# Collecting weighted messages in split halves: one 512-column matmul a tile and one-hots from one comparison

## What was changed

Each gathered row is weighted on VectorE, in place, for a whole block in one instruction (128x3584). ScalarE copies the weighted block to an f32r tile, the high part, and VectorE subtracts that from the weighted block to give the low part. High and low parts lie side by side, and one f32r matmul of 512 columns takes both. The one-hots of a block come from one comparison (128x1792) with both operands broadcast, without weights. The two halves of the PSUM tile are added by a reduction on VectorE, where ScalarE copied before. A gather buffer is used again when the low part of its block is done. One-hots, sums, results and PSUM tiles have two buffers where they had three. SyncE's loads and stores are issued in another order.

```diff
-        hot = [sb(f"hot{u}", [P, B, P]) for u in range(RING)]
+        halves = [sb(f"halves{u}", [P, B, 2, D], F32R) for u in range(SPLITS)]
+        hot = [sb(f"hot{u}", [P, B, P], F32R) for u in range(SPLITS)]
...
-                wait(pool, sum_done, i - 2)
+                wait(pool, low_got, i - RING + 1)
...
+            def one_hots(i):
+                v = i % 2
+                wide = [P, B, P]
+                wait(dve, sum_done, i - 1)
+                nc.vector.tensor_tensor(hot[v][:, :, :], iota_row[:, :].unsqueeze(1).broadcast_to(wide),
+                                        low_local[:, i, :].unsqueeze(2).broadcast_to(wide), ALU.is_equal)
...
+            def scaled(i):
+                u = i % RING
+                dve.wait_ge(msg_here[u], 16 * B * (i // RING + 1))
+                nc.vector.tensor_tensor(msg[u][:, :, :], msg[u][:, :, :],
+                                        weight[:, i, :].unsqueeze(2).broadcast_to([P, B, D]), ALU.mult
+                                        ).then_inc(scaled_got, 1)
+
+            def low_part(i):
+                u, v = i % RING, i % 2
+                dve.wait_ge(high_got, i + 1)
+                nc.vector.tensor_tensor(halves[v][:, :, 1, :], msg[u][:, :, :], halves[v][:, :, 0, :].bitcast(F32),
+                                        ALU.subtract).then_inc(low_got, 1)
+
+            def finish(i):
+                u, v = i % RING, i % 2
+                dve.wait_ge(sum_done, i + 1)
+                nc.vector.tensor_reduce(sums[v][:, :], sum_ps[v][:, :, :].rearrange("p j d -> p d j"), AX.X,
+                                        ALU.add).then_inc(sums_got, 1)
...
-                for t in range(B):
-                    last = nc.vector.tensor_scalar(hot[u][:, t, :], iota_row[:, :],
-                                                   local_flat[:, bass.ds(i * B + t, 1)],
-                                                   weight_flat[:, bass.ds(i * B + t, 1)], ALU.is_equal, ALU.mult)
...
+            for i in range(BLOCKS):
+                one_hots(i)
+                scaled(i)
+                if i > 0:
+                    finish(i - 1)
+                low_part(i)
+            finish(LAST)
...
-                nc.scalar.copy(sums[u][:, :], sum_ps[u][:, :]).then_inc(sums_got, 1)
+                act.wait_ge(scaled_got, i + 1)
+                nc.scalar.copy(halves[v][:, :, 0, :], msg[u][:, :, :]).then_inc(high_got, 1)
...
-                    last = nc.tensor.matmul(sum_ps[u][:, :], hot[u][:, t, :], msg[u][:, t, :], start=t == 0,
-                                            stop=t == B - 1 and isinstance(i, int) and i == 0)
+                    last = nc.tensor.matmul(sum_ps[v][:, :, :], hot[v][:, t, :], halves[v][:, t, :, :], start=t == 0,
+                                            stop=t == B - 1 and i == 0)
```

More of the change, by code:

```diff
@@ L1275, in sem @@
             return ctx.enter_context(nc.semaphore(name))
+        SPLITS = 2
         msg = [sb(f"msg_in{u}", [P, B, D]) for u in range(RING)]
+        halves = [sb(f"halves{u}", [P, B, 2, D], F32R) for u in range(SPLITS)]
+        hot = [sb(f"hot{u}", [P, B, P], F32R) for u in range(SPLITS)]
         x1 = [sb(f"x1_in{u}", [P, D]) for u in range(RING)]
-        hot = [sb(f"hot{u}", [P, B, P]) for u in range(RING)]
-        onward = [sb(f"onward{u}", [P, P]) for u in range(RING)]
-        sums = [sb(f"sums_c{u}", [P, D]) for u in range(RING)]
@@ L1282, in collect @@
-        result = [sb(f"result{u}", [P, D]) for u in range(RING)]
-        sum_ps = [ctx.enter_context(nc.psum_tensor(f"sum_ps_c{u}", [P, D], F32)) for u in range(RING)]
+        onward = [sb(f"onward{u}", [P, P]) for u in range(2)]
+        sums = [sb(f"sums_c{u}", [P, D]) for u in range(2)]
+        result = [sb(f"result{u}", [P, D]) for u in range(2)]
+        sum_ps = [ctx.enter_context(nc.psum_tensor(f"sum_ps_c{u}", [P, 2, D], F32)) for u in range(2)]
         msg_here = [sem(f"msg_here{u}") for u in range(RING)]
@@ L1286, in collect @@
         x1_in = [sem(f"x1_landed{u}") for u in range(RING)]
-        out_done = [sem(f"out_done{u}") for u in range(RING)]
-        hot_got, onward_got = sem("hot_got_c"), sem("onward_got")
+        out_done = [sem(f"out_done{u}") for u in range(2)]
+        scaled_got, high_got, low_got = sem("scaled_got"), sem("high_got"), sem("low_got")
         sum_done, sums_got, result_got = sem("sum_done"), sem("sums_got_c"), sem("result_got")
         block = ctx.enter_context(nc.Block())
+        LAST = BLOCKS - 1
@@ L1292, in _, with load @@
         @block.sync
         def _(sp):
-            def store(i, j, u):
-                wait(sp, result_got, i + 1)
+            firsts = {}
+            def load(i):
+                u = i % RING
+                wait(sp, result_got, i - RING + 1)
                 sp.nop(nofuse=True)
[L1297 to L1302, removed]
@@ L1304, in body @@
-            def body(j, u):
-                i, _, _ = step(j, u)
-                wait(sp, result_got, i - 2)
-                sp.nop(nofuse=True)
[L1308 to L1315, removed]
@@ L1316, in _, with store @@
-            for u in range(RING):
-                sp.wait_ge(out_done[u], 16 * len(range(u, BLOCKS, RING)))
+                firsts[i] = sp.value_load(low_base[0:1, i:i + 1], min_val=0, max_val=N - P)
+                sp.dma_start(x1[u][:, :], x1_rows[bass.ds(firsts[i], P), :]).then_inc(x1_in[u], 16)
+            def store(i):
+                u = i % 2
+                wait(sp, out_done[1 - u], 16 * ((i + 1) // 2))
+                sp.wait_ge(result_got, i + 1)
+                sp.nop(nofuse=True)
+                sp.dma_start(out[bass.ds(firsts.pop(i), P), :], result[u][:, :]).then_inc(out_done[u], 16)
@@ L1319, in _ @@
+            load(0)
+            load(1)
+            for i in range(BLOCKS):
+                if i + 2 < BLOCKS:
+                    load(i + 2)
+                store(i)
+            for u in range(2):
+                sp.wait_ge(out_done[u], 16 * len(range(u, BLOCKS, 2)))
         @block.gpsimd
         def _(pool):
-            def body(j, u):
-                i, _, _ = step(j, u)
-                wait(pool, sum_done, i - 2)
+            for i in range(BLOCKS):
+                u = i % RING
+                wait(pool, low_got, i - RING + 1)
@@ L1329, in body @@
                                                             axis=0)).then_inc(msg_here[u], 16)
-            rounds(pool, body, BLOCKS, RING)
         @block.vector
         def _(dve):
[L1335 to L1344, removed]
-                                               ALU.add).then_inc(result_got, 1)
@@ L1347, in body @@
-            def body(j, u):
-                i, _, _ = step(j, u)
-                wait(dve, sum_done, i - 2)
-                for t in range(B):
-                    last = nc.vector.tensor_scalar(hot[u][:, t, :], iota_row[:, :],
-                                                   local_flat[:, bass.ds(i * B + t, 1)],
-                                                   weight_flat[:, bass.ds(i * B + t, 1)], ALU.is_equal, ALU.mult)
[L1354 to L1359, removed]
@@ L1361, in _ @@
-            rounds(dve, body, BLOCKS, RING)
-            finish(BLOCKS - 1, (BLOCKS - 1) // RING, (BLOCKS - 1) % RING)
+            def one_hots(i):
[5 more added lines that the diff above has]
+                if i > 0:
+                    nc.vector.tensor_scalar(onward[v][:, :], iota_row[:, :], low_shift[:, i:i + 1], None,
+                                            ALU.is_equal)
@@ new lines, in finish @@
+            def finish(i):
[3 more added lines that the diff above has]
+                                        ALU.add).then_inc(sums_got, 1)
+                dve.wait_ge(x1_in[u], 16 * (i // RING + 1))
+                wait(dve, out_done[v], 16 * (i // 2))
+                dve.wait_ge(sums_got, i + 1)
+                nc.vector.scalar_tensor_tensor(result[v][:, :], sums[v][:, :], 0.0, x1[u][:, :], ALU.max,
+                                               ALU.add).then_inc(result_got, 1)
@@ L1364, in _ @@
+            for i in range(BLOCKS):
+                one_hots(i)
+                scaled(i)
+                if i > 0:
+                    finish(i - 1)
+                low_part(i)
+            finish(LAST)
         @block.scalar
         def _(act):
[L1366 to L1369, removed]
-                nc.scalar.copy(sums[u][:, :], sum_ps[u][:, :]).then_inc(sums_got, 1)
-            rounds(act, body, BLOCKS, RING)
+            for i in range(BLOCKS):
+                u, v = i % RING, i % 2
+                act.wait_ge(scaled_got, i + 1)
+                nc.scalar.copy(halves[v][:, :, 0, :], msg[u][:, :, :]).then_inc(high_got, 1)
@@ L1374, in _ @@
         @block.tensor
         def _(pe):
[L1376 to L1380, removed]
-                for t in range(B):
-                    last = nc.tensor.matmul(sum_ps[u][:, :], hot[u][:, t, :], msg[u][:, t, :], start=t == 0,
```

(10 more changed lines are left out.)

## The program it belongs to

```python
h = jnp.maximum(_layernorm(x, axis=-1), 0.0)
x = x + attention(h, src, dst)
h = jnp.maximum(_layernorm(x, axis=-1), 0.0)
all_msg = jnp.einsum('nf,rfo->rno', h, weight)       # 16 relations, 12500 nodes, 256
msg = all_msg[rel_type, src] * norm                  # norm is edge_weight1
gate = jax.nn.sigmoid(all_gate[rel_type, src])[:, None]
agg = jax.ops.segment_sum(msg * gate, dst, num_segments=12500)
x = x + jax.nn.relu(agg)
```

## Baseline

| what | value |
|---|---|
| median of 3 runs | 6540.05 us (6539.34 to 6540.74) |
| the profiled execution | 6542.56 us, span 6541.0 us |
| busy over the span | PE 73%, VectorE 56%, GpSimd 53%, ScalarE 33% |
| granted TensorE clock, mean of the span | 0.84 of full speed |
| chain that ended last | GpSimd 24%, all of it the gathers of `collect`; issue 8% |
| 5600 to 6500 us, inside `collect` | PE busy 457.74 us of 900, VectorE 218.49, ScalarE 19.37, GpSimd 681.62 |
| same stretch | granted clock 0.73, DMA engines 0.41 busy, 120 GB/s |

### One profiled run, no edit

The page is one execution under the profiler, slowest core; times in us unless marked ns, Lnnn a source line. Parts: engine busy times, 40 slices in busy tenths (PEclk is TensorE's granted clock), DMA queues, the critical chain, the costliest instruction groups (busy, mean ns, idle before and its releaser), DMA issues. The chain is left out here.

```text
span 6541.0 us, 72268 instructions
## 1 busy us (share of the span) xinstructions
PE 4742.4 (73%) x22204; PEld 3653.5 (56%) x22204; DVE 3686.8 (56%) x7463; ACT 2138.1 (33%) x5299; POOL 3497.2 (53%) x3736
## 2 busy tenths in 40 slices
PE   4664888888888888887899999994555554554555
PEld 3443566666666666665688888883444443443444
DVE  4554899999999999998444444442222222222222
ACT  2332444444444444443555555550000000000000
POOL 1122766666666766674000000006777777777776
PEclk8776888888888888888899999997777777777777
DMA  6233766666666666664444444444444444444443
GB/s 99 110 112 93 209 197 195 198 196 197 195 199 195 198 196 197 196 197 142 178 191 191 189 190 189 191 189 126 119 121 120 119 120 120 120 119 121 120 119 109
DMA packets 430886, 1043.50 MB, mean 160 GB/s; under 512 B 135536, under 2 KB 228120, under 8 KB 405416
## 3 DMA queue, kind: packets, MB, share of 16 engines
q0 software_dynamic: 237248, 726.98, 38.1%
q1 hardware_dynamic: 132464, 308.49, 12.5%
q10 hardware_dynamic: 60792, 3.40, 1.1%
HBM read 743.19 MB, written 295.32 MB: 159 GB/s over the span
## 5 line engine op out<-in xcount | busy, mean ns | idle before, releaser
L618 POOL DMA_INDIRECT kvg<-kv_rows,src_idx x1666 | 1695.1, 1017 | 755.4 <-issue 500.4
L1326 POOL DMA_INDIRECT msg_in<-msg_rows,msg_idx x1666 | 1584.0, 951 | 556.4 <-issue 507.2
L1382 PE MATMUL sum_ps_c<-msg_in,hot 128*128 128x256 f32 x3332 | 1016.2, 478 | 1041.6 <-DMA msg_in<-msg_rows,msg_idx 1041.6
L1382 PEld LDWEIGHTS sum_ps_c<-msg_in,hot 128*128 128x128 f32 x3332 | 813.1, 248 | 1244.7 <-issue 1086.0
L1344 DVE SCALAR_TENSOR_TENSOR result<-sums_c,x_in 128x256 f32<-128x256 f32 x119 | 50.6, 425 | 1594.4 <-ACT sums_c L1370 1594.4
L871 PE MATMUL qe_ps<-q_win,onehotT 128*128 128x256 bf16 x4998 | 836.0, 337 | 6.9 <-DVE kvg L640 6.9
L646 DVE TENSOR_REDUCE score<-kvg 128x112 f32<-128x3584 f32 x119 | 786.0, 6605 | 0.0
L882 PE MATMUL sum_ps<-kvg,onehot 128*128 128x264 f32 x3332 | 765.4, 387 | 3.5 <-DVE kvg L715 3.5
L1370 ACT COPY sums_c<-sum_ps_c 128x256 f32<-128x256 f32 x119 | 44.3, 372 | 2065.3 <-PE sum_ps_c L1388 2031.1
L871 PEld LDWEIGHTS qe_ps<-q_win,onehotT 128*128 128x128 bf16 x4998 | 575.7, 119 | 201.5 <-issue 40.0
L882 PEld LDWEIGHTS sum_ps<-kvg,onehot 128*128 128x128 f32 x3332 | 625.2, 190 | 106.7 <-DVE kvg L715 5.1
(11 more groups left out here) (183 smaller groups left out, 5790.8 us busy)
## 6 DMA issues: line engine op xcount, KB each, us to landing
msg_rows<-msg SPq DMA_DIRECT2D x196, 1024.0 KB, 4.1
kvg<-kv_rows,src_idx POOLq DMA_INDIRECT x1666, 4.0
msg_in<-msg_rows,msg_idx POOLq DMA_INDIRECT x1666, 2.8
kv_rows<-kv POOLq DMA_DIRECT2D x98, 256.0 KB, 2.3
q_win<-q_rows SPq DMA_DIRECT2D x119, 192.0 KB, 4.2
q_rows<-q POOLq DMA_DIRECT2D x98, 192.0 KB, 2.4
agg_rows<-sums SPq DMA_DIRECT2D x119, 132.0 KB
x_in<-x_rows SPq DMA_DIRECT2D x119, 128.0 KB, 2.3
```

The costliest lines, as they stand in the source:

```text
L618: pool.indirect_dma_start(out=kv[u][:, t, 0:2 * D], out_offset=None, in_=kv_rows, in_offset=bass.IndirectOffsetOnAxis(ap=src_idx[:, i, t:t ...
L1326: pool.indirect_dma_start(out=msg[u][:, t, :], out_offset=None, in_=msg_rows, in_offset=bass.IndirectOffsetOnAxis(ap=msg_idx[:, i, t:t + 1 ...
L1382: last = nc.tensor.matmul(sum_ps[u][:, :], hot[u][:, t, :], msg[u][:, t, :], start=t == 0, stop=t == B - 1 and isinstance(i, int) and i == 0)
```

## Timing with the edit

Run time went up by 12.3%.

| | before | after |
|---|---|---|
| median | 6539.67 us | 7346.55 us |
| span of the profiled execution | 6541.0 us | 7350.9 us |
| sum of the 1666 gathers of `collect` on GpSimd | 1584.0 us | 2384.9 us |
| first to last gather of `collect`, start to start | 2090.3 us | 2891.2 us |

The ratio is 1.1234, with a 95% interval of 1.1221 to 1.1246: the kernel is 807 us slower. The stages ahead of the collection are as they were; its first gather starts at 4433.9 us, before at 4432.6.

A forecast was written before the change was run, and what follows sets the result against it. The prediction took GpSimd's gathers to bound the collection. To 6540 us it added 865 us of gather delay under the new VectorE passes, the longer end and lost small delays offsetting, about 7400; it forecast 7380 us, 6820 to 7490.

The forecast's parts named there:

- The gathers bound the stage, and TensorE's saving is off the path: In the collection, 1666 GpSimd gathers, 1584.0 us busy plus 556.4 us between them, set the time; TensorE's idle ends on them.
- A gather cannot begin until the running VectorE instruction ends: Read from attention's 4.09 us pass with two SBUF inputs: two gathers starting within it took 1.14 and 1.70 us.
- 7.3 us lost a block, 865 us in all: Gather delay in the collection under the three new VectorE passes: 7.3 us a block over 119 blocks, 865 us.
- The term that was off is the weighting: Gather delay under the weighting pass of about 3.9 us: met 0.6 us after its start on average, 3.3 us lost.
- The one-hots' 0.7 us: The one-hots directly follow the low part; one gather slips in between, and about 0.7 us is lost a block.
- 10 us for the longer end, and 10 us back from small delays under the old one-hots: Kernel's end grows about 10 us by two VectorE passes and ScalarE's copy, less TensorE time; some 10 us of delays go.
- The forecast of 7380 us: Predicted time of the changed kernel, range 6820 to 7490 us, with a chance of 0.91 that it is slower.
- The rival: a loss by VectorE's busy time, near 6810 us: Gathers in the collection lose 0.94 us in 4.09 of VectorE's pass, 2.2 us a block; no chance of its own given.
- The way not to be slower: broadcast operands and long passes leave the gathers alone: In the collection the new passes do not delay gathers and time stays at 6540 us; chance of the same 0.06.

## Afterwards

### Why the prediction was right

The main cause of the 807 us is that GpSimd's gathers stand still while VectorE runs the new whole-block passes with two SBUF inputs. In the trace after, three gathers a block are held, one by each pass, and the gathers lose 801 us more than before: 328 under the weighting, 400 under the low part and 82 under the one-hots, less what they lost before.

- *The gathers bound the stage, and TensorE's saving is off the path.* Right. TensorE's matmuls of the stage fell from 1016.2 to 665.0 us and nothing of it came back; GpSimd's share of the chain that ended last went from 24% to 32%.
- *A gather cannot begin until the running VectorE instruction ends.* Right in what it cost here, and shown from both sides. With the weights and the iota row read from PSUM, at the same length of passes, the kernel took 6971.4 us; with the low part computed for one of 14 tiles only as well, 6561.35 us. One pass of 3.9 us with two SBUF inputs, put into the kernel before, raised its time by 349 us.
- The wording of that step was too wide in one respect: not every VectorE instruction does it. A pass of 3.89 us with one input in PSUM delayed no gather that began inside it. It was also too narrow in another: with the passes cut into one instruction a tile, a gather under 14 short one-hot pieces waited for the end of all 14, in 108 of 119 blocks.
- *7.3 us lost a block, 865 us in all.* A little too large (and 119 times 7.3 us is 869): the held gathers lost 810 us, 6.8 us a block. The term that was off is the weighting. It was put at 3.3 us, as if a gather met the pass 0.6 us after its start on average; it measured 2.8 us. The phase hardly varies: the weighting starts when the last gather lands, and the next gather to be held begins 0.89 to 1.08 us later in every block. The low part, 7.1 us behind the weighting, meets one after 0.38 us, and 3.4 us were lost. The one-hots' 0.7 us was met.
- *10 us for the longer end, and 10 us back from small delays under the old one-hots.* About right: from the start of the last gather to the end it took 25.8 us where it had taken 18.1, and the gathers of the kernel before had lost 8 us.
- *The forecast of 7380 us.* It lies 20 us under the sum that it was added up from, about 7400, and no reason is given; that it came within 33 us of the measured 7346.55 is in part luck.
- *The rival: a loss by VectorE's busy time, near 6810 us.* Wrong. With each pass cut into 14 pieces, one a tile, the same work kept VectorE busy for longer (4.79 us for the low part, not 3.89), and the time fell from 7346.55 to 6770.57 us.
- *The way not to be slower: broadcast operands and long passes leave the gathers alone.* It did not happen; the broadcast weighting with both inputs in SBUF held a gather in every block.

The kernel before had shown the difference in its attention stage. There a reduction over as many columns, with one SBUF input, runs beside gathers, in the timeline of the kernel before:

```profile
2010.40 6.59 DVE L646 TENSOR_REDUCE score<-kvg 128x112 f32<-128x3584 f32 x1
2011.26 0.94 POOL L618 DMA_INDIRECT kvg<-kv_rows,src_idx  x1 [1.37 <-PE sum_ps L882]
2013.78 0.94 POOL L618 DMA_INDIRECT kvg<-kv_rows,src_idx  x1 [1.58 <-issue]
2015.02 0.95 POOL L618 DMA_INDIRECT kvg<-kv_rows,src_idx  x1 [0.30 <-issue]
```

Gathers take 0.94 and 0.95 us inside it, though it is longer than any of the new passes.

The Trainium skill, page "SBUF — State Buffer", section "Who interferes with whom", states that a VectorE instruction with two SBUF inputs contends with a GpSimd instruction that reads SBUF, because its second input comes through a read interface that both share. The runs agree: 3.4 us lost under a pass of 3.89 us with both inputs in SBUF, none under one of the same length with an input in PSUM. The Trainium skill, same page, section "Summary: rules for kernel authors", adds that for such a pair the second one to issue blocks fully until the first has finished. The trace after agrees for the gathers: each that was held ended 0.81 to 0.86 us behind its pass, where an undisturbed one takes 0.95. It does not show it the other way round: the weighting took 3.89 us in every block, though a gather was already running when it began in 118 of 119. In "Who interferes with whom" the Trainium skill also says that a `tensor_tensor` did not stall DMAs, and infers that making descriptors needs the write interface. For these indirect gathers the measurement says otherwise: those that met one took, in one block, 3.67, 4.33 and 1.63 us, not 0.95. That it is the reading of the indices in SBUF that is held fits, but no run here shows it.

### What to carry to other kernels

Where GpSimd issues the transfers that bound a stage, cost every VectorE instruction beside it by its inputs: a whole-block pass with two in SBUF held a gather in block after block, and with one of the two in PSUM, or in a reduction with a single input, it was not held. Other instructions with a single input need a look at the trace (below). Fewer and longer instructions with two SBUF inputs were then the worse choice (7346.55 us, against 6770.57 in pieces), even on an engine with time to spare; operands that are used again and again, as weights and the iota row here, can be put into PSUM. Before taking work off an engine, see in the trace what it waits for: TensorE waited for gathers, and 351 us less of matmuls was worth nothing.

### What the runs showed of the hardware that had not been expected

- Cutting a pass does not always let a gather in. With each of the three passes cut into 14 pieces, one a tile, a gather lost about 0.1 us between pieces of 256 columns (14 in 4.79 us). Under 14 pieces of 128 columns (2.92 us) a gather that began some 1.2 us into them waited for the end of the whole run, in 108 of 119 blocks, and lost 1.6 us each time, 170 of the 228 us that this kernel's gathers lost. In nine of the other 11 blocks a gather began 0.2 us into the same 14 pieces, and it and the two behind it lost nothing, while two of the pieces began 0.04 to 0.05 us late. And between two whole-block passes, the low part and the one-hots, a waiting gather gets in. What decides it was not tried.
- A single input is not always harmless. In the kernel with the low part of one tile, the constant in the other low halves was written before the loop by two VectorE casts with one SBUF input, and each held a gather by more than 1 us:

```profile
4433.99 2.13 POOL L1333 DMA_INDIRECT msg_in<-msg_rows,msg_idx  x1 [0.30 <-issue]
4434.25 3.94 DVE L1379 CAST halves<-weight 128x3328 fp32r<-128x3328 f32 x2
4436.42 2.32 POOL L1333 DMA_INDIRECT msg_in<-msg_rows,msg_idx  x1 [0.30 <-issue]
```

- In the kernel before with one long pass more, a gather that met the second of two memsets of 3.04 us took 4.00 us, while the two that began inside the first took 0.98 and 0.95 us. These are single events, and what sets them apart was not tried.
- The old one-hots, 14 instructions with one SBUF input and two per-partition scalars, delayed the gathers too, but by 5.6 us in the whole stage.
